# Seven block products in place of eight in the up projection, with fc2 as a stage of its own

### What does this kernel compute?

```python
hidden = layernorm(x)                                   # [4, 2048, 4096], after attention
logits = einsum('bsh,he->bse', hidden, gate_w)          # 8 experts, top 2 are summed
h = relu(einsum('bsh,hi->bsi', hidden, up_w)) ** 2      # "up":   4096 -> 8192
shared = einsum('bsi,ih->bsh', h, down_w)               # "down": 8192 -> 4096
latent = einsum('bsh,hl->bsl', hidden, fc1_w)           # "fc1":  4096 -> 2048
expert = einsum('bsl,lm->bsm', latent, expert_w)        # 2048 -> 2048
moe = expert * sum(top2 logits)
routed = einsum('bsl,lh->bsh', moe, fc2_w)              # "fc2":  2048 -> 4096
out = x + layernorm(layernorm(shared + routed) * gamma + beta)
```

### What does the change do?

The up weights and the activations are cut into 2x2 blocks: `A11`..`A22` are 2,048 input by 128 output blocks of the weights (A's first digit is the output chunk, the second the half of the input), `b11`..`b22` are 16 chunks by 512 tokens of `hid` (the first digit is the half of the input, the second the half of the tokens). A quadruple of outputs, two feature chunks by two halves of tokens, took eight groups of 16 matmuls; it now takes seven, on sums of blocks. The sums of activations are made once, the sums of weights for each of 32 quadruples, in bf16 on VectorE. ScalarE copies four of the seven products out of PSUM, and VectorE combines all seven in float32 and applies the squared ReLU. A weight block is now its own load of 512 KB into one of eight units whose roles rotate.

The order of stages is now: fc2 alone (16 chunks, plain stores to `pa_d`), up (first 32 chunks), down A (32 chunks, added to `pa_d` by accumulating DMAs from six buffers), up (second 32 chunks), down B, last stage. The ring has four slots in fc2, three in down A, four in down B. All ten `WdC` tiles of the last stage are now loaded in down B; before, four of them were loaded in the second half of up.

```diff
-F_EX, F_UA, F_UB = 32, 64, 128
-T_EX, T_UA, T_DA, T_UB, T_DB, T_END = 16, 24, 56, 104, 136, 160
+F_EX = 32
+T_EX, T_F, T_DA, T_DB, T_END = 16, 24, 40, 72, 96
+D_A, D_B, D_C = 64, 128, 192
+W_A, W_B = 8, 32
+SLOT_A = (2, 0, 1)
+SLOT_B = (1, 2, 0, 3)
+M3, M5, M1, M6, M2, M7, M4 = range(1, 8)
...
+FIRST_UNITS = (
+    {"A11": 2, "A12": 3, "A22": 6, "A21": 7, "SA5": 4, "SA1": 5, "SA2": 0, "SPARE": 1},
+    {"A11": 0, "A12": 1, "A22": 2, "A21": 3, "SA5": 4, "SA1": 5, "SA2": 7, "SPARE": 6},
+)
+TAKES_OVER = {"A11": "SPARE", "A12": "A11", "A22": "SA5", "A21": "SA1",
+              "SA5": "A21", "SA1": "SA2", "SA2": "A12", "SPARE": "A22"}
...
+            if q == 0:
+                if role == "A11":
+                    g.wait_ge(wt_used, 7 if half == 0 else W_A + 23)
+                elif role == "A22":
+                    if half == 0:
+                        g.wait_ge(dn_mm, 56)
+                    else:
+                        g.wait_ge(wt_used, W_A + 24)
+            elif role == "A11":
+                if q > 1:
+                    g.wait_ge(u_mm, 7 * (qn - 2) + M4)
+                elif half == 0:
+                    g.wait_ge(dn_mm, 64)
+                else:
+                    g.wait_ge(pa_st[4], 16 * pa_uses(4))
+                    g.wait_ge(pa_st[5], 16 * pa_uses(5))
+            elif role == "A12":
+                g.wait_ge(ws_rdy, 5 * (qn - 1) + 4)
+                g.wait_ge(u_mm, 7 * (qn - 1) + M3)
+            elif role == "A22":
+                g.wait_ge(u_mm, 7 * (qn - 1) + M5)
+            else:
+                g.wait_ge(u_mm, 7 * (qn - 1) + M1)
+            src = Wup[2 * qn + i][:, 16 * j:16 * j + 16].rearrange("p a b -> p (a b)")
+            g.dma_start(unit(qn, role)[:], src).then_inc(wo_un_ld[UNIT[qn][role]], 16)
...
+        def add_first(fb):
+            for tc in range(8):
+                n = 8 * fb + tc
+                if fb == 0:
+                    g.wait_ge(row_st[tc], 128)
+                g.wait_ge(pa_ev, n + 1)
+                g.dma_start(pa_d[tc, :, 512 * fb:512 * fb + 512], sta[n % NST][:],
+                            accum_op=ALU.add).then_inc(pa_st[n % NST], 16)
...
+        for n in range(T_DA):
+            load_tile(n)
+        for qn in range(16):
+            for role in LOADED:
+                load_block(qn, role)
+        for n in range(T_DA, T_DB):
+            load_tile(n)
+            if n >= T_DA + 5 and (n - T_DA) % 4 == 1:
+                add_first((n - T_DA - 5) // 4)
+        for role in LOADED:
+            load_block(16, role)
+        add_first(7)
+        for qn in range(17, 32):
+            for role in LOADED:
+                load_block(qn, role)
+        k = 0
+        for n in range(T_DB, T_END):
+            load_tile(n)
+            fb, t = divmod(n - T_DB, 3)
+            if t == 2 and fb < 7:
+                for _ in range((2, 2, 2, 1, 1, 1, 1)[fb]):
+                    g.wait_ge(u_mm, 224)
+                    g.dma_start(wc[k][:], WdC[k]).then_inc(wc_ld, 16)
+                    k += 1
+            if t == 2 and fb >= 1:
+                add_second(fb - 1)
...
+        def product(half, q, m, w, x):
+            n = 7 * q + m - 1
+            bank_free(half, n)
+            for c in range(16):
+                mm = t.matmul(psp[:, n % 8], w[:, 128 * c:128 * c + 128], x[:, c],
+                              start=(c == 0), stop=(c == 15))
+            mm.then_inc(u_mm, 1)
...
         def up(half):
-            f0 = F_UA if half == 0 else F_UB
-            for ic in range(32):
-                n = (T_UA if half == 0 else T_UB) + ic
-                wait_tile(n)
-                for h in range(2):
-                    f = f0 + 2 * ic + h
-                    e = f - f0
-                    if e < 4:
-                        if half == 0:
-                            t.wait_ge(moe_ev, 29 + e)
-                        else:
-                            t.wait_ge(pa_ev, 56 + e + 1)
-                    else:
-                        t.wait_ge(rl_ev, 64 * half + e - 3)
-                    fgroup(f, wf[ring_slot(n)], 32, hid[h], h)
+            for q in range(16):
+                qn = 16 * half + q
+                wait_block(qn, "A11")
+                product(half, q, M3, unit(qn, "A11"), hid[1][:, 0:16])
+                t.wait_ge(ws_rdy, 5 * qn + 1)
+                product(half, q, M5, unit(qn, "SA5"), hid[1][:, 16:32])
+                t.wait_ge(ws_rdy, 5 * qn + 2)
+                product(half, q, M1, unit(qn, "SA1"), x1)
+                t.wait_ge(ws_rdy, 5 * qn + 4)
+                product(half, q, M6, unit(qn, "A21"), x6)
+                product(half, q, M2, unit(qn, "SA2"), hid[0][:, 0:16])
+                t.wait_ge(ws_rdy, 5 * qn + 5)
+                product(half, q, M7, unit(qn, "A12"), x7)
+                wait_block(qn, "A22")
+                product(half, q, M4, unit(qn, "A22"), hid[0][:, 16:32])
...
+        def hid_sum(m):
+            k, p = divmod(m, 4)
+            c = slice(4 * p, 4 * p + 4)
+            if k == 0:
+                ins = v.tensor_add(x1[:, c], b11[:, c], b22[:, c])
+            elif k == 1:
+                ins = v.tensor_add(x6[:, c], b11[:, c], b12[:, c])
+            elif k == 2:
+                ins = v.tensor_add(x7[:, c], b21[:, c], b22[:, c])
+            elif k == 3:
+                ins = v.tensor_sub(b12[:, c], b12[:, c], b22[:, c])
+            else:
+                ins = v.tensor_sub(b21[:, c], b21[:, c], b11[:, c])
+            ins.then_inc(hx_rdy, 1)
...
+        def block_sum(qn, k):
+            half, q = divmod(qn, 16)
+            un_of = UNIT[qn]
+            if k == 0:
+                v.wait_ge(wo_un_ld[un_of["A11"]], UNIT_LD[qn]["A11"])
+                v.wait_ge(wo_un_ld[un_of["A12"]], UNIT_LD[qn]["A12"])
+                if q > 0:
+                    v.wait_ge(u_mm, 7 * (qn - 1) + M6)
+                elif half == 0:
+                    v.wait_ge(wt_used, 8)
+                else:
+                    v.wait_ge(dn_mm, D_A + 64)
+                ins = v.tensor_add(unit(qn, "SA5")[:], unit(qn, "A11")[:], unit(qn, "A12")[:])
+            elif k == 1:
+                v.wait_ge(wo_un_ld[un_of["A22"]], UNIT_LD[qn]["A22"])
+                if q > 0:
+                    v.wait_ge(u_mm, 7 * (qn - 1) + M2)
+                ins = v.tensor_add(unit(qn, "SA1")[:], unit(qn, "A11")[:], unit(qn, "A22")[:])
+            elif k == 2:
+                v.wait_ge(wo_un_ld[un_of["A21"]], UNIT_LD[qn]["A21"])
+                if q > 0:
+                    v.wait_ge(u_mm, 7 * (qn - 1) + M7)
+                elif half == 0:
+                    v.wait_ge(dn_mm, 64)
+                ins = v.tensor_add(unit(qn, "SA2")[:], unit(qn, "A21")[:], unit(qn, "A22")[:])
+            elif k == 3:
+                v.wait_ge(ws_rdy, 5 * qn + 3)
+                ins = v.tensor_sub(unit(qn, "A21")[:], unit(qn, "A21")[:], unit(qn, "A11")[:])
+            else:
+                v.wait_ge(ws_rdy, 5 * qn + 1)
+                ins = v.tensor_sub(unit(qn, "A12")[:], unit(qn, "A12")[:], unit(qn, "A22")[:])
+            ins.then_inc(ws_rdy, 1)
+
+        def squared_relu(dst, src):
+            v.scalar_tensor_tensor(dst, src, 0.0, src, ALU.max, ALU.mult).then_inc(h_ev, 1)
+
+        def up_combine(half):
+            for k in range(5):
+                block_sum(16 * half, k)
+            if half == 0:
+                for tc in range(8):
+                    v.wait_ge(row_st[tc], 128)
+            for q in range(16):
+                qn = 16 * half + q
+                p3, p5, p1, p2 = (tp[k][:] for k in range(4))
+                more = q < 15
+
+                def bank(m):
+                    return psp[:, (7 * q + m - 1) % 8]
+
+                if qn > 0:
+                    v.wait_ge(h_ev, 4 * qn)
+                v.wait_ge(u_cp, 4 * qn + 2)
+                v.tensor_add(p2, p3, p5)
+                v.drain()
+                squared_relu(hb[:, 2 * q, 512:1024], p2)
+                if more:
+                    block_sum(qn + 1, 0)
+                v.wait_ge(u_mm, 7 * qn + M6)
+                v.tensor_add(p3, p3, bank(M6)).then_inc(u_rd, 1)
+                v.drain()
+                v.wait_ge(u_cp, 4 * qn + 3)
+                v.tensor_add(p3, p3, p1)
+                if more:
+                    block_sum(qn + 1, 1)
+                v.drain()
+                v.wait_ge(u_cp, 4 * qn + 4)
+                v.tensor_sub(p3, p3, p2)
+                v.drain()
+                squared_relu(hb[:, 2 * q + 1, 512:1024], p3)
+                v.wait_ge(u_mm, 7 * qn + M7)
+                v.tensor_sub(p5, bank(M7), p5).then_inc(u_rd, 1)
+                v.drain()
+                v.tensor_add(p5, p5, p1)
+                if more:
+                    block_sum(qn + 1, 2)
+                    block_sum(qn + 1, 3)
+                v.wait_ge(u_mm, 7 * qn + M4)
+                v.drain()
+                v.tensor_add(p5, p5, bank(M4))
+                v.tensor_add(p2, p2, bank(M4)).then_inc(u_rd, 1)
+                v.drain()
```

(184 more changed lines are left out.)

99 lines of the change are left out of this document (51 added, 48 removed).

### What does the profiler show before the change?

One profiled execution on the slowest core, in us unless ns is written; L12 is line 12 of the kernel. 1 busy time (PEld: TensorE's weight loads), 2 busy tenths in 40 slices (PEclk: granted clock), 3 DMA queues, 4 the chain that ended last, 5 costly groups with the idle time before them and its releaser, 6 DMA issues.

```text
span 3285.5 us, 37790 instructions; the slowest of 8 cores (3268.0 to 3285.5 us)
## 1 busy us (share of the span) xinstructions
PE 3187.7 (97%) x16184; PEld 1552.6 (47%) x16184; DVE 630.0 (19%) x1041; ACT 482.3 (15%) x709; POOL 184.6 (6%) x309
## 2 busy tenths in 40 slices
PE   6999999999999999999999999999999999999995
PEld 2377447844444444444444444444444444444442
DVE  3596010044710011000000000000000000011187
ACT  2123100124710000000000000000000000000065
POOL 1000000000000000000000000000000000122000
PEclk8999999999999999999999999999999999999998
DMA  9774564404873444444444555555544442899799
GB/s 158 119 124 74 94 109 72 76 16 141 260 151 65 77 75 75 76 75 76 76 77 102 103 103 103 103 103 103 105 88 88 88 92 37 152 160 156 166 230 204
DMA packets 62085, 357.13 MB, mean 109 GB/s; under 512 B 7264, under 2 KB 7648, under 8 KB 26592
## 3 DMA queue, kind: packets, MB, share of 16 engines
q0 software_dynamic: 43920, 272.71, 48.5%
q1 hardware_dynamic: 18000, 82.00, 7.6%
HBM read 530.92 MB, written 67.11 MB: 182 GB/s over the span
## 4 chain that ended last, share of the span: by engine, by line
PE 90%; DMA 4%; DVE 2%; issue 1%; ACT 1%; DVEq 1%; ACTq 0%; SPq 0%; POOL 0%; POOLq 0%
PE psp L602 37%; PE psp L678 29%; PE psp L417 9%; PE psp L426 7%; DMA out<-xs 3%; PE psp L730 2%; PE psp L551 2%; PE psp L530 2%; PE psp L473 1%; DMA xc<-xb 1%; DMA xs<-xn 1%; DVE xc L749 1%; DMA wf<-WdB 1%; DVE pt L976 0%; PE psp L578 0%
## 5 line engine op out<-in xcount | busy, mean ns | idle before, releaser
L602 PE MATMUL psp<-hid,wf 128*128 128x512 bf16 x5120 | 1110.2, 380 | 1.2 <-DVE hid L881 1.2
L602 PEld LDWEIGHTS psp<-hid,wf 128*128 128x128 bf16 x5120 | 501.8, 98 | 607.8 <-issue 7.0
L678 PE MATMUL psp<-wf,hb 128*128 128x512 bf16 x3456 | 749.2, 380 | 4.0 <-DMA wf<-WdB 4.0
L678 PEld LDWEIGHTS psp<-wf,hb 128*128 128x128 bf16 x3456 | 338.5, 98 | 413.2 <-issue 6.7
L948 DVE TENSOR_TENSOR hb<-rl 128x512 bf16<-128x512 bf16 x128 | 54.5, 426 | 1493.1 <-ACT rl L1180 1493.1
L678 PE MATMUL psp<-wf,moe 128*128 128x512 bf16 x1024 | 222.3, 379 | 0.0
L1180 ACT ACTIVATE rl<-psp 128x512 bf16<-128x512 f32 x128 | 76.4, 597 | 919.2 <-PE psp L602 919.2
L417 PE MATMUL psp<-xc,w 128*128 128x512 bf16 x896 | 200.0, 386 | 8.0 <-DVE xc L749 8.0
L678 PEld LDWEIGHTS psp<-wf,moe 128*128 128x128 bf16 x1024 | 100.2, 98 | 120.8
L417 PEld LDWEIGHTS psp<-xc,w 128*128 128x128 bf16 x896 | 88.0, 99 | 119.6 <-issue 17.8
L730 PE MATMUL psp<-wc,hb 128*128 128x512 bf16 x640 | 138.3, 379 | 0.0
(11 more groups left out here) (148 smaller groups left out, 1600.7 us busy)
## 6 DMA issues: line engine op xcount, KB each, us to landing
wf<-Wup POOLq DMA_DIRECT2D x64, 1024.0 KB, 8.9
wf<-Wf POOLq DMA_DIRECT2D x32, 1024.0 KB, 9.0
wf<-WdA POOLq DMA_DIRECT2D x32, 1024.0 KB, 9.1
xc<-xb POOLq DMA_DIRECT2D x16, 1024.0 KB, 51.7
xs<-xn SPq DMA_DIRECT2D x8, 2048.0 KB, 11.0
out<-xs SPq DMA_DIRECT2D x8, 2048.0 KB, 16.2
pa_d<-sta SPq DMA_DIRECT2D x64, 256.0 KB, 6.2
wf<-WdB POOLq DMA_DIRECT2D x16, 1024.0 KB, 19.4
```

Of the source, the lines that this page charges most:

```text
L602: mm = t.matmul(psp[:, f % 4], w[:, 128 * c:128 * c + 128], x[:, c] if nk == 32 else x[:, c, 512 * h:512 * h + 512], start=(c == 0), stop= ...
L678: mm = t.matmul(psp[:, tc], src[:, c, 128 * tc:128 * tc + 128], w[:, 512 * k:512 * k + 512], start=(is_start and k == 0), stop=(is_stop an ...
```

### How fast was the old version?

| | before |
|---|---|
| median of 3 executions | 3285.61 us (3284.41 to 3553.87) |
| span of the profiled execution, slowest core | 3285.5 us |
| spans of the eight cores | 3268.0 to 3285.5 us |
| mean granted TensorE clock, per core | 0.988 to 0.992 |
| TensorE matmul busy | 3187.7 us (97%) |
| VectorE busy | 630.0 us (19%) |
| ScalarE busy | 482.3 us (15%) |
| GpSimd busy | 184.6 us (6%) |

### What was expected?

The prediction took the up projection to be bound by TensorE, its matmuls filling all 442.0 us of the first half. Its terms summed as 3285.6 - 111 + 14 = 3189 us, with a range of 3168 to 3228 us.

### What happened to the run time?

Faster: a run takes 3.3% less time than it did.

The changed kernel is faster: the ratio of its times to those of the kernel before is 0.9672, with a 95% interval of 0.9653 to 0.9691. It took 3177.31 and 3175.62 us, against 3284.41, 3285.61 and 3285.67 us before. Executions in which the cores of a die ran at a clearly lower granted TensorE clock (here 3241.52 and 3769.94 us, which make the median of all four 3209.41 us, and 3553.87 us before) are left out, here and in what follows. The profiled execution's own time is 3177.31 us, its span on the slowest core 3175.7 us.

What follows compares the result with a forecast made beforehand.

Steps and rivals of the forecast that it cites:

- The main cause: Up projection, bound by TensorE: 512 of its 4,096 matmuls go, at 0.217 us each, which is 111 us.
- VectorE keeps up: Up: VectorE's weight sums and float32 operations take 17 to 20 us for a quadruple, within TensorE's 24.3 us.
- The strongest way to a slower kernel: Up: drains, semaphore waits and PSUM reads stretch VectorE's round from 20 to over 28 us; 3371 us at 30; slower 0.05.
- The prediction's formula: Up, with VectorE setting the pace: 3189 + 32 x 5.7 = 3371 us at 30 us a round.
- The term of 14 us for losses: TensorE waits some 10 us in down B or at the last stage's first matmul; second up half's start, a few us.
- The tile's price: Down B: a weight tile takes 5.8 us of the DMA engines; four more make 314 us, over the stage's 306.

### Why was the prediction right, and which term was too large?

**The main cause: 512 matmuls fewer on the engine that sets the end.** TensorE was busy for every microsecond of both up halves at full clock, so a matmul taken out there is worth its full distance to the next. The prediction put this at 111 us. The two halves fell from 442.0 to 386.8 us each, 110.5 us together. With the seven products alone undone, and the new order of stages, the smaller loads and the new stores kept, both halves went back to 442.0 us and the kernel took 3286 to 3290 us (3316 us in a fourth execution, with two cores at a granted clock of 0.98), against 3283.0 us for the kernel before. Nothing but the products brings the gain.

**VectorE keeps up: right.** The prediction counted 17 to 20 us of its work for a quadruple (the four outputs that seven products give), which takes TensorE 24.3 us. The trace shows 13.97 us in 24.18 us: the prediction bounded a weight sum by 1.7 to 2.3 us, and it takes 1.22 us. The Trainium skill (VectorE: DVE Perf Modes, The perf-mode tier table) gives 1,224 ns for an addition of two bf16 tensors of this length in SBUF, and 2,293 ns in float32. The trace agrees with the first, with 1,225 ns. With three of the five weight sums of each quadruple made three times over, VectorE was busy for 85% of the first half of up and TensorE did not wait there at all; only 2.1 us of waits for sums came of it, all at the start of the second half. So about 7 of the 10 us that VectorE is idle in a round are shown to be usable.

**The strongest way to a slower kernel: real, and far off.** The prediction said that VectorE would set the pace if its round for a quadruple were stretched past TensorE's, with 3371 us at 30 us a round. With three of the five weight sums made five times over the round took 31.2 us and the kernel 3415.6 us. The prediction's formula gives 3410 us for such a round, but that it comes so near is partly luck: it starts from 3189 us, which was 12.5 us too high, and leaves out 6 us more in down B (318.0 against 311.8 us), 2 us each ahead of fc2 and behind the last matmul. The two up halves themselves grew by 228 us, where the formula has 221 us.

**The term of 14 us for losses: mis-sized.** The prediction added 10 us for down B, since four more weight tiles (chunks of the last stage's weights, loaded ahead) make 314 us of DMA work, more than the stage's 306, and 4 us for the start of the second half of up. Measured were 2.1 us more in down B, with a wait of 6.0 in place of 4.0 us, and nothing at the second half. That is why the kernel came out at 3176.5 us and not at 3189. The forecast held because its large term was right to 0.5 us; the small one was too large by 12 us.

- The tile's price was right, and the amount added was not. Down B with all ten of the last stage's chunks shows a DMA share of 0.98 in 311.8 us, which is 305.6 us of DMA time, and with six chunks 0.93 in 303.9 us, 282.6 us: 23.0 us for four tiles, or 5.7 us a tile, give or take 0.8 as the shares are rounded. The prediction set these 23 us on top of the stage as it was. But the new order also took two weight tiles out of the stage: one of its 24 was issued ahead of its first matmul before, and three are now. So it moves 51.51 MB in place of 48.97, 2.54 MB more and not the 4.2 MB of four tiles. DMA time is 5.9 to 6.0 us per MB in all three kernels, so the addition is 15 us on 291 us (0.94 of 309.7 us): 306 us, beside 303.9 us that the stage's matmuls take without a wait, and not 314.
- The Trainium skill (Perfetto Trace Analysis, Identifying the Most-Contended Engine) calls the occupancy of the 16 DMA engines misleading and asks for the use of HBM instead. The trace agrees as far as this: the last stage of the changed kernel moved 225 GB/s at a share of 0.94, down B 165 GB/s at 0.98.
- The wait that came is that of one tile behind a burst: behind two chunks and eight stores in the queue it landed after 41.72 us and was needed 6.0 us sooner. With four chunks fewer such waits were gone on every core, and the kernel took 3170.6 us. The old wait of 4.0 us at the stage's second tile went too, which the prediction had not counted. That tile was issued 0.7 us behind the stage's first matmul before, and is issued 13.1 us ahead of it now. With the seven products undone it was issued ahead of it as well, and on none of its cores was there a wait at the second tile, nor is there one on any core of the changed kernel, so this comes of the new stages and not of the products.
- At the second half of up ScalarE did wait 9.1 us for the accumulating DMAs, as was foreseen. TensorE did not: it has eight banks to fill before it needs the first copy. VectorE's first sum for the second quadruple was done at 2322.7 us, and TensorE reached the product that uses it at 2332.7 us.

### What carries over to other kernels?

Where TensorE has no gaps and VectorE is idle, as here, trading one product in eight for sums pays in full, as long as the other engine's round stays below TensorE's new, shorter round; count it in the row of the operation's own shape and type, and leave some room for waits and drains (28.4 us of work made a round of 31.2 us here). To know how much room is left, repeat a harmless operation until TensorE starts to wait. When transfers are moved between stages, count what each kernel issues inside the stage: tiles that now go ahead of it make room for those that come in. Then look at the landing time of the tile that comes behind a burst and at when it is needed.

### What did the runs show of the hardware?

- A wait of about 5 us on TensorE cost more than itself. In the kernel with three sums made five times over, with waits of 155.7 us for the fourth sum and 4.3 us for others, the two up halves grew by 228 us (494.5 and 507.1 us in place of 386.8 each). The other 68 us are longer busy time of the same matmuls, at a granted clock of 0.93 in the first half: 43% on top of the waits. The loss sits in the product right behind a wait (granted clock 0.67 in one, and 1.00 in the six products behind it). With the sums made three times over, TensorE waited 1.4 us once; the next product took 3.61 us, and nothing was lost.
- The landing time of one 1,024 KB tile ran from 8.9 us (the median in up before) to 41.72 us (one tile in down B after), at DMA shares of 0.42 and 0.98.
- In down B, on the slowest cores, 1 MB moved cost 5.9 to 6.0 us of the 16 DMA engines' time, whether 47.31, 48.97 or 51.51 MB were moved.
- With VectorE busy for 85% of the time in long bf16 additions, a matmul of TensorE still came every 0.2158 us, as in the changed kernel, and GpSimd's 62 load instructions of the stretch took 32.75 us against 32.74 us. No contention between these engines could be seen.
